# Sixty per cent of down's weights converted to bf16 inside DRAM ahead of their stage

## What was changed

GpSimd issues 96 more transfers. Each reads one f32 granule of down in DRAM and writes it as bf16 to a new DRAM tensor: 40 between the conv and fc1, 7 in fc1, 8 in expert, 41 in up. They share GpSimd's DMA queue with the weight loads. In each column block the granules with `gr % 5` of 0, 2 or 4 are such. Down's loads of these, in both passes, read the bf16 copy; the other 64 granules are read as before. A wait for all 96 stands ahead of the first load of down.

```diff
+CVT = tuple((f, gr) for f in range(FB) for gr in range(NGR) if gr % 5 in (0, 2, 4))
...
+    dcvt = nc.dram_tensor("downbf", [len(CVT), 128, 2048], BF16, kind="Internal").ap()
...
     def pool_program(po):
+        cvt = Tally()
+
+        def convert(n):
+
+            for _ in range(n):
+                f, gr = CVT[cvt.v]
+                po.dma_start(dcvt[cvt.v], ddown[f, gr]).then_inc(sem["cvt"], 16)
+                cvt.up()
...
         po.dma_start(wo_sb.rearrange("p (k c) -> p k c", k=PAIRS), dwo.rearrange("k p c -> p k c")).then_inc(
             sem["wo"], 16)
+        convert(14)
         po.wait_ge(sem["fm"], unit_at("q", 7, 1) + 1)
         for f in range(4):
             po.dma_start(proj_sb[f], dproj[f]).then_inc(sem[f"pw{f}"], 16)
+        convert(8)
         po.wait_ge(sem["fm"], unit_at("v", 7, 1) + 1)
         for f in range(4, 6):
             po.dma_start(proj_sb[f], dproj[f]).then_inc(sem[f"pw{f}"], 16)
+        convert(9)
         po.wait_ge(sem["om"], NHB)
         for f in range(6, 8):
             po.dma_start(proj_sb[f], dproj[f]).then_inc(sem[f"pw{f}"], 16)
+        convert(9)
...
             po.dma_start(dst, src).then_inc(ws[slot_of(g)], 16)
+            if E_PAIR <= g < E_EXP and g % 4 == 3:
+                convert(1)
+            if E_EXP <= g < E_UP and g % 2 == 1:
+                convert(1)
+            if g >= E_UP and g % 4 == 3:
+                convert(1)
+            if E_UP <= g < E_UP + 72 and g % 8 == 5:
+                convert(1)
+        po.wait_ge(sem["cvt"], 16 * len(CVT))
         for g in range(E_DOWN, E_END):
             slot_free(po, PREV[g])
             f, gr = (g - E_DOWN) // NGR, (g - E_DOWN) % NGR
-            po.dma_start(wslot[slot_of(g)], ddown[f % FB, gr]).then_inc(ws[slot_of(g)], 16)
+            src = dcvt[CVT.index((f % FB, gr))] if (f % FB, gr) in CVT else ddown[f % FB, gr]
+            po.dma_start(wslot[slot_of(g)], src).then_inc(ws[slot_of(g)], 16)
```

More of the change, by code:

```diff
@@ L172 @@
     "ws0", "ws1", "ws2", "ws3", "ws4", "ws5", "sm", "sw", "scp", "dq", "eu", "hc", "hd", "hl",
-    "gbl", "dg", "md", "du", "da", "ds", "cva", "cra", "cvb", "crb", "cok",
+    "gbl", "dg", "md", "du", "da", "ds", "cva", "cra", "cvb", "crb", "cok", "cvt",
     "x2a", "x2b", "x2c", "x2d", "xb", "ffa", "fin", "oa", "ob", "oc", "od",
```

## The computation

```python
# layer 0 (sandwich); x is (2, 4096, 4096) f32
x = x + _layernorm(attn(_layernorm(x)))   # conv of width 3 to q, k, v; q/k/v/o; blocks of 128; proj
x = x + _layernorm(ffn(_layernorm(x)))

def ffn(hidden_states, ...):              # HID 4096, INT 8192, LAT 2048
    routing_weights, _ = top_k(hidden_states @ gate_w, 2)
    h = relu(hidden_states @ up_w) ** 2
    shared_out = h @ down_w
    x_latent = hidden_states @ fc1_w
    moe_out = (x_latent @ expert_w) * sum(routing_weights)
    routed_out = moe_out @ fc2_w
    return _layernorm(shared_out + routed_out, ln_gamma, ln_beta)
```

## Baseline

| | before |
|---|---|
| time, median of 3 runs | 3480.87 us (3478.59 to 3768.22) |
| profiled execution, its own time | 3479.6 us |
| its span, slowest core | 3478.6 us |
| spans of the 8 cores | 3465.6 to 3478.6 us |
| TensorE matmul busy | 3237.1 us (93%) |
| down's matmuls (L843), busy | 1122.6 us, 5120 of them |
| their wait for down's weights | 60.6 us, 19 times |
| landing of a down granule, median | 7.2 us after issue |
| landing of an up granule, median | 7.4 us after issue |

### One profiled run, no edit

The page is one execution under the profiler, slowest core; times in us unless marked ns, Lnnn a source line. Parts: engine busy times, 40 slices in busy tenths (PEclk is TensorE's granted clock), DMA queues, the critical chain, the costliest instruction groups (busy, mean ns, idle before and its releaser), DMA issues.

```text
span 3478.6 us, 40464 instructions; the slowest of 8 cores (3465.6 to 3478.6 us)
## 1 busy us (share of the span) xinstructions
PE 3237.1 (93%) x15616; PEld 1474.2 (42%) x15616; DVE 1231.2 (35%) x1656; ACT 677.4 (19%) x1387; POOL 400.4 (12%) x668
## 2 busy tenths in 40 slices
PE   3899999999999999999999999899999988989990
PEld 2444444444444444444444444344444433434440
DVE  6433333332456642344444444401100132310018
ACT  5200000004455000122222322101100111100012
POOL 0011111110000000000000000111111111111115
PEclk8899999999999999999999999999999999999995
DMA  7567677665654455555555555799999999999972
GB/s 214 106 116 116 111 116 116 113 100 83 125 209 182 85 91 108 97 102 96 102 101 92 102 94 103 136 185 167 173 168 173 153 218 195 189 216 155 153 128 97
DMA packets 127455, 468.54 MB, mean 135 GB/s; under 512 B 14497, under 2 KB 33185, under 8 KB 120226
## 3 DMA queue, kind: packets, MB, share of 16 engines
q0 software_dynamic: 98944, 354.53, 61.6%
q1 hardware_dynamic: 27026, 111.18, 9.3%
q10 hardware_dynamic: 1296, 0.24, 0.0%
HBM read 774.22 MB, written 46.14 MB: 236 GB/s over the span
## 4 chain that ended last, share of the span: by engine, by line
PE 87%; DMA 7%; DVE 3%; issue 1%; ACT 1%; POOL 0%; DVEq 0%; ACTq 0%; POOLq 0%; SPq 0%
PE ps L843 29%; PE ps L606 27%; PE ps L704 19%; DMA pool<-downw 5%; PE ps L771 3%; PE ps L815 3%; PE ps L538 1%; DMA pool<-xpad 1%; PE ps L595 1%; DVE pool L1469 1%; PE ps L533 1%; DMA pool<-wq 1%; PE ps L526 1%; PE ps L769 1%; ACT pool L883 1%
## 5 line engine op out<-in xcount | busy, mean ns | idle before, releaser
L843 PE MATMUL ps<-pool 128*128 128x512 bf16 x5120 | 1122.6, 382 | 60.6 <-DMA pool<-downw 60.6
L606 PE MATMUL ps<-pool 128*128 128x512 bf16 x4368 | 943.6, 379 | 1.6 <-DVE pool L1275 0.8
L843 PEld LDWEIGHTS ps<-pool 128*128 128x128 bf16 x5120 | 502.6, 98 | 680.5 <-issue 91.7
L704 PE MATMUL ps<-pool 128*128 128x512 bf16 x3072 | 665.6, 380 | 1.0 <-ACT pool L883 1.0
L606 PEld LDWEIGHTS ps<-pool 128*128 128x128 bf16 x4368 | 427.2, 98 | 517.2 <-issue 3.0
L704 PEld LDWEIGHTS ps<-pool 128*128 128x128 bf16 x3072 | 301.1, 98 | 365.1 <-issue 4.2
L1404 DVE SCALAR_TENSOR_TENSOR pool<-ps,pool 128x512 bf16<-128x512 f32 x64 | 44.3, 692 | 876.0 <-PE ps L843 876.0
L498 POOL DMA_DIRECT2D pool<-downw x320 | 169.2, 529 | 1023.2 <-PE ps L843 973.5
L1037 ACT ACTIVATE ps<-ps 128x512 f32<-128x512 f32 x64 | 37.1, 580 | 985.5 <-DVE pool L1404 985.5
L994 ACT ACTIVATE pool<-ps 128x512 f32<-128x512 f32 x156 | 93.2, 598 | 531.8 <-PE ps L606 404.7
L1102 DVE TENSOR_TENSOR pool<-pool 128x2048 bf16<-128x2048 bf16 x48 | 58.8, 1225 | 333.4 <-DMA pool<-wconv 333.4
(11 more groups left out here) (188 smaller groups left out, 2065.3 us busy)
## 6 DMA issues: line engine op xcount, KB each, us to landing
pool<-downw POOLq DMA_DIRECT2D x320, 512.0 KB, 7.2
pool<-wconv POOLq DMA_DIRECT2D x144, 512.0 KB, 6.3
pool<-upw POOLq DMA_DIRECT2D x128, 512.0 KB, 7.4
pool<-xpad SPq DMA_DIRECT2D x17, 2048.0 KB, 10.4
pool<-fc1w POOLq DMA_DIRECT2D x32, 512.0 KB, 7.5
x2sp<-pool SPq DMA_DIRECT2D x8, 2048.0 KB, 6.3
pool<-x2sp SPq DMA_DIRECT2D x8, 2048.0 KB, 20.0
pool<-projw POOLq DMA_DIRECT2D x8, 1024.0 KB, 16.5
```

The lines of the kernel that those rows point to most:

```text
L606: it = te.matmul(pbf[pair_bank(j, i)], w[:, k * 128 : (k + 1) * 128], x[:, k * 512 : (k + 1) * 512], start=(k == 0), stop=(k == 15))
L704: it = te.matmul(pbf[conv_bank(m, q)], w[:, j * 128 : (j + 1) * 128], forms[q][:, k * 512 : (k + 1) * 512], start=(k == 0), stop=(k == DC ...
L843: it = te.matmul(pbf[bk], lhs, wslot[slot_of(g)][:, j * 512 : (j + 1) * 512], start=(k == 0), stop=(k == 79))
```

## Forecast, written ahead of the run

The prediction took down to be bound by TensorE as long as the weights arrive. From 3481 us it took off 57 and 12 us in down and added 12 us in attention: 3424 us, range 3404 to 3470.

## Measured

New time over old: 1.0151, so slower.

The changed kernel took 3542.2 us (median of 4 runs, 3526.82 to 3561.19), the kernel before 3481.89 us. The ratio is 1.0151 with a 95% interval of 1.0079 to 1.0222: slower by 1.5%, and the interval leaves open whether it is more than 2%. The ratio is taken from fast runs alone, so the 3768.22 us in the slower state of the chip, one of four runs before, is not in it, and it is not the quotient of the two medians (1.0173).

A forecast was written before the change was run, and what follows sets the result against it.

The forecast's parts named there:

- What bounds down, and what there was to win: In down, TensorE is the bound as long as weights arrive; 77 us can be won there and no more.
- Half the bytes, half the time: In down, 512 KB landed needs 3.17 us with a cast, 1.53 us without; mean share near 0.64.
- 69 us back in down: In down, 57 us come back from 2800 to 3100 us, and 12 of 20 us at the start.
- Conversions in up cost nothing: In up, 41 conversions of 3.17 us raise the share from 0.54 to about 0.71; nothing is lost.
- 12 us lost in attention and projection: In attention, 40 conversions bring 127 us into 260 us with 0.53 in use, filling it; 12 us lost.
- The way in which it could end slower: DRAM to DRAM transfers take several times 3.17 us; up's weights queue behind 41, some 50 us lost there; 3550 us.

## Looking back

### Why the prediction was wrong

The forecast was 3424 us, and 3542.2 us was measured. A conversion is one of the 96 new transfers, from a granule in f32 to one in bf16, both in DRAM. The share is the mean busy share of the core's 16 DMA engines, and times by stage are those of core 3 unless another is named.

The main cause of the outcome is the 40 conversions issued between the conv and fc1. They fill the DMA engines while the projection streams x in and x2 out, and the projection took 218 us in place of 148. Without them the kernel took 3451.1 us against 3488.4 (ratio 0.9895), with them 3542.2 against 3481.9. On top of that, in the profiled run cores 0 and 1 ran much of fc1 at a granted clock of 0.81. That run took 3553 us, and the one of 3561 us has such a pair too by its mean clocks; the two runs without one took 3527 and 3531 us.

**What bounds down, and what there was to win.** The forecast said that TensorE bounds down, that it lost 77 us to late weights, and that no more could be won. This holds: at 4.636 matmuls per us down needs 1104 us, it took 1183 before, and the best variant, without the 40 conversions and with 16.3 MB of x2 loads taken out, took 1120.

**Half the bytes, half the time.** The forecast took 3.17 us of all engines for 512 KB landed with a cast and 1.53 us without, from the totals of the two queues, and put the mean share in down near 0.64. The quiet part of down, with the loads of up activations in it, fell from 0.98 to 0.70, and from 3182 to 3382 us it is 0.65. This holds.

**69 us back in down.** The forecast took 57 us back in the second pass and 12 at the start, as the mean share left room. Measured: 35.6 us (36 to 44 over the cores). By the matmuls that the stretches lack, some 27 of the 57 us and 9 of the 12 came back (estimates). The step that failed is reading room off a mean share. In the kernel without the 40 conversions the mean between 2740 and 3100 us was 0.83, but in the 20 us behind three transfers of 2 MB that start together (at 2769 and at 3027 us) it was 0.99 to 1.01:

```profile
2760.00:2780.00 20.00, 20.00 (x94) 9.07 (x93) 10.73 (x37) 8.58 (x26) 2.70 (x6) 1.00 0.88 239
2780.00:2800.00 20.00, 12.57 (x53) 5.14 (x51) 7.92 (x14) 4.12 (x3) 2.04 (x4) 0.90 1.01 293
...
3020.00:3040.00 20.00, 20.00 (x93) 8.91 (x91) 0.00 (x0) 0.00 (x0) 3.00 (x6) 1.00 1.01 278
3040.00:3060.00 20.00, 10.08 (x34) 3.73 (x34) 0.00 (x0) 0.00 (x0) 1.58 (x3) 0.80 0.99 290
3060.00:3080.00 20.00, 20.00 (x80) 8.39 (x79) 4.90 (x14) 4.60 (x14) 2.11 (x4) 0.86 0.78 175
```

The weights' ring is five granules of 3.45 us, 17 us in all. Three transfers of 2 MB started together need at 1.53 us per 512 KB some 18 us of all engines (an estimate), shared with the weights, and the two granules that TensorE waited for there landed 20.7 and 25.9 us after issue. Cutting the x2 loads to 128 columns brought 2740 to 3100 us from 1524 to 1670 matmuls. Reading all of down in bf16 and keeping the x2 loads gave 1623, although its mean share was the lower of the two, 0.65 against 0.73. In the last row TensorE is busy throughout and yet does 80 matmuls instead of 93: the granted clock, 0.86, is a mean of the levels 2.4 and 1.2 GHz after the idle time (0.50 from 3060 to 3064 us, 1.00 from 3068 us on), and that adds to the stall.

The Trainium skill's page "DMA: Bandwidth & Descriptors", section "Issuing engines are not separate DMA queues", says that transfers started by scalar, sync or gpsimd run on the same 16 DMA engines and interleave. The trace agrees: weights issued by GpSimd landed 14 to 26 us after issue in the waits beside SyncE's 2 MB loads, instead of a median of 4 to 6.

**Conversions in up cost nothing.** Those of up, fc1 and expert were charged with nothing. They raise up's share from 0.54 to between 0.70 and 0.73, and up's matmuls keep their pace, 2781 in 600 us against 2777. For up it holds. From fc1 to up together core 3 took 1055.8 us against 1056.8 before, and five of the eight cores lost nothing; the sixth lost 4 us, and cores 0 and 1 lost 27 and 22 us in the profiled run. On core 0, 21 of the 27 are fc1, with the granted clock at 0.81 up to some 1360 us, where cores 2 and 3 have 1.00. The other 6 fall in expert, where two moe stores took 19 and 22 us to land. For expert, nothing was too little: in the kernel without the 40 conversions five of eight cores lost 1.4 to 7.1 us there, with the share on core 1 at 0.89 where it had been 0.54, and with only 14 of the 40 kept core 3 lost 7 us (1063.1). No core of the kernel before has this wait.

**12 us lost in attention and projection.** The forecast took 40 conversions of 3.17 us, 127 us, into a stretch of 260 us with a share of 0.53, which they fill, at a loss of 12 us. This is the step that turned the sign. Measured: 77.6 us, up to 92 on other cores. Three things were wrong in it:
- The price. A conversion was charged as a casting load, 3.17 us. With only the first 14 of the 40 kept, 840 to 880 us had a share of 1.00 at 109 GB/s, where it is 0.03 without them: 4.8 us each. In up the price held. Its last 600 us had a share of 0.70 at 124 GB/s where the kernel before had 0.54 at 97: 96 us for 16.2 MB, or 30.9 granules, 3.1 us each. The row of the changed kernel:

```profile
1676.00:2276.00 600.00, 600.00 (x2781) 272.01 (x2780) 277.66 (x322) 177.10 (x300) 67.95 (x130) 1.00 0.70 124
```

- The room. From 820 to 1080 us 0.47 of 260 us, or 122 us, was free, and the forecast's own 127 us was already more. At 4.8 us the 40 need 192 us, 70 more than that (an estimate; from 780 to 820 us the share was 1.10 before, so there was no room ahead of it). Projection became 70 us longer, and it started 8.5 us late behind a bias row of 8 KB that took 30.6 us to land. That the two 70s agree so well is in part luck, as a share is a mean and the stretch was chosen by hand.
- The form of the work. In projection x is loaded, used, stored as x2, and the next x goes into the same tile; a late landing holds up the next. With the 17 conversions that stood ahead of the last four projection weights moved behind them, the wait for weights (53 us) went, the wait of VectorE for x became 99.6 us, and the kernel took 3532.8 us. So it is the full engines and not the order of the queue. With only the first 14 of the 40, which run in the idle stretch, the projection took 147.7 us, as before.

**The way in which it could end slower.** The forecast named a transfer from DRAM to DRAM that costs several times 3.17 us, with up's weights late. The price rose to 1.5 times that, in attention, and up was not starved. The kernel became slower by another road than the one named.

In sum, the forecast had -69 + 12 = -57 us, and on core 3 it was -35.6 + 77.6 - 1.0 = +41.0.

### What to carry to other kernels

Work that is moved to "idle" transfer time needs a budget for each stretch: the free share times its length, against the price of that very transfer, measured where it will run. If it comes out over full, expect the excess back as loss where loads and stores form a chain, as it came here. A mean share of 0.83 left no room where three 2 MB transfers started together; compare the burst's length with the depth of the ring. With the engines full, moving transfers within a queue changed only who waited.

### What the runs showed of the hardware

- A DMA from DRAM to DRAM with a cast from f32 to bf16 took about 4.8 us of all engines per 512 KB written where 14 of them ran back to back, and 3.1 us where one or two were issued per 24 us. Why was not tried; all cores run the same program in both. One reading fits: with 1 MB read and 512 KB written 4.8 us is 1.5 times 3.17 us, as the bytes of DRAM are 1.5 times those of a casting load (an estimate: some 330 GB/s of DRAM traffic per core for both). No run separates it from others.
- With the stalls of the projection the granted clock fell to a mean of 0.77 from 1000 to 1080 us (core 3, changed kernel). It is 0.90 from 1180 to 1250 us, but that comes with the stage: the kernel before has 0.88 in the same work, from 1102 to 1172 us. In the profiled run of the changed kernel cores 0 and 1 stayed at 0.81 from some 1230 to some 1360 us, while cores 2 and 3 were back at 1.00. The kernel with 17 of the conversions moved behind the projection's weights has no such pair where it took 3529 to 3534 us. Whether the conversions bring it about stays open.
